# Where the low parts of the FFN's Gelu tiles are subtracted: GpSimd or VectorE

**Trace summary.** The page is one execution under the profiler, slowest core; times in us unless marked ns, Lnnn a source line. Parts: engine busy times, 40 slices in busy tenths (PEclk is TensorE's granted clock), DMA queues, the critical chain, the costliest instruction groups (busy, mean ns, idle before and its releaser), DMA issues.

```text
span 2557.5 us, 42181 instructions
## 1 busy us (share of the span) xinstructions
PE 2285.1 (89%) x15654; PEld 2128.8 (83%) x15654; DVE 2056.7 (80%) x3393; ACT 1516.2 (59%) x2669; POOL 1318.8 (52%) x1442
## 2 busy tenths in 40 slices
PE   0035999999999999999999999999999999999997
PEld 0034899999999999989999999999999999999887
DVE  8857788888888888888888888888888888888742
ACT  7023466666666666666666666666666666666654
POOL 7022455555555554555555554555555554555333
PEclk9987899999999999999999999999999999999998
DMA  6201101111110101111110101111110101111100
GB/s 200 70 5 37 39 30 34 42 42 42 42 42 22 42 30 34 42 42 42 42 42 22 42 30 34 42 42 42 42 42 22 41 30 34 42 42 38 38 22 9
DMA packets 44977, 103.66 MB, mean 41 GB/s; under 512 B 4320, under 2 KB 21344, under 8 KB 44768
## 3 DMA queue, kind: packets, MB, share of 16 engines
q1 hardware_dynamic: 41600, 89.37, 10.9%
q10 hardware_dynamic: 3168, 11.54, 1.4%
HBM read 88.31 MB, written 12.58 MB: 39 GB/s over the span
## 4 chain that ended last, share of the span: by engine, by line
DVE 31%; PE 29%; POOL 21%; issue 10%; ACT 8%; DMA 1%; ACTq 0%; DVEq 0%; SPq 0%; POOLq 0%
PE bank L1347 29%; POOL hb L569 9%; POOL ha L569 2%; DVE t L1131 2%; DVE kk L1175 2%; DVE e L1104 2%; POOL x L551 2%; POOL Vt L511 2%; ACT L658 2%; DVE sw L1095 2%; POOL kk L561 1%; DVE e L1121 1%; POOL e L534 1%; DVE x L1187 1%; DVE hx L1204 1%
## 5 line engine op out<-in xcount | busy, mean ns | idle before, releaser
L569 POOL TENSOR_TENSOR ha<-gt,ha 128x256 fp32r<-128x256 f32 x512 | 435.3, 859 | 625.3 <-ACT gt L810 393.6
L1347 PE MATMUL bank<-hb,W_h 128*128 128x256 f32 x4096 | 551.3, 289 | 13.6 <-POOL hb L569 13.6
L1347 PE MATMUL bank<-ha,W_h 128*128 128x256 f32 x4096 | 552.3, 287 | 9.0 <-POOL ha L569 9.0
L1347 PEld LDWEIGHTS bank<-hb,W_h 128*128 128x128 f32 x4096 | 511.1, 189 | 32.1 <-POOL hb L569 20.1
L1347 PEld LDWEIGHTS bank<-ha,W_h 128*128 128x128 f32 x4096 | 514.5, 188 | 20.1 <-POOL ha L569 15.2
L658 ACT ACT_TABLE_LOAD x324 | 415.7, 1283 | 7.0 <-PE bank L1347 1.2
L1347 PE MATMUL bank<-hx,W 128*128 128x256 f32 x2048 | 312.4, 295 | 15.4 <-DVE gt L1209 10.2
L810 ACT ACTIVATE gt<-bank,prm 128x256 f32<-128x256 f32 x512 | 244.9, 478 | 125.8 <-POOL hb L569 92.6
L1347 PEld LDWEIGHTS bank<-hx,W 128*128 128x128 f32 x2048 | 271.4, 191 | 32.7 <-DVE gt L1209 16.2
L1347 PE MATMUL bank<-xn,wcs 128*128 128x256 f32 x1024 | 247.8, 385 | 13.5 <-DMA wcs<-w_cs 8.1
L569 POOL TENSOR_TENSOR hb<-gt,hb 128x256 fp32r<-128x256 f32 x256 | 245.8, 989 | 16.3 <-ACT gt L810 16.2
(11 more groups left out here) (219 smaller groups left out, 4035.4 us busy)
## 6 DMA issues: line engine op xcount, KB each, us to landing
wcs<-w_cs SPq DMA_DIRECT2D x128, 512.0 KB, 3.8
st<-h ACTq DMA_DIRECT2D x16, 512.0 KB, 3.5
out<-hres SPq DMA_DIRECT2D x32, 256.0 KB, 4.1
cin<-c_in SPq DMA_DIRECT2D x33, 128.0 KB, 2.1
pq<-tpq SPq DMA_DIRECT2D x32, 128.0 KB, 2.2
st<-w ACTq DMA_DIRECT2D x6, 512.0 KB, 4.3
tpq<-tg_b SPq DMA_DIRECT2D x4, 512.0 KB, 4.0
tpq<-tg SPq DMA_DIRECT2D x4, 512.0 KB, 4.0
```

Of the source, the lines that this page charges most:

```text
L569: eng.tensor_tensor(split_to(u, 1), gt[:, u % 2], split_to(u, 0), ALU.subtract).then_inc(*c_pool.step(f"l{u}"))
L1347: return eng.matmul(out_, w, x, start=start, stop=stop, **kws)
```

**Starting point.**

| what | value |
|---|---|
| median of 3 runs | 2562.31 us (2562.01 to 2565.26) |
| the profiled execution's own time | 2559.49 us |
| its span in the trace | 2557.5 us |
| mean granted TensorE clock | 0.983 |
| PE busy | 2285.1 us, 89% |
| DVE busy | 2056.7 us, 80% |
| ACT busy | 1516.2 us, 59% |
| POOL busy | 1318.8 us, 52% |
| chain that ended last | DVE 31%, PE 29%, POOL 21%, issue 10%, ACT 8% |

**Reference program.**

```python
h = _L0_tok_ref(log_dt, inv_A_real, A_imag, B_ri, x, 256)         # S4D kernel, (32, 256, 256)
h = _layernorm(h + _L0_attn_ref(h, ...))                          # RWKV time mix and channel mix
h = _layernorm(h + _L0_ffn_ref(h, ...))

def _L0_ffn_ref(x, ...):                                          # weights are small integers
    h = silu(tlin(x, w1, w1_s)) * tlin(x, w2, w2_s)               # 256 -> 1024
    h = gelu(tlin(h, h1, h1_s), approximate=False)                # 1024 -> 1024
    h = gelu(tlin(h, h2, h2_s), approximate=False)                # 1024 -> 1024
    return tlin(h, w3, w3_s)                                      # 1024 -> 256
```

**Patch.** The 16 subtractions of tiles 8 to 23 move from GpSimd's list to VectorE's, at the places shown, and the waits for them move to VectorE's semaphore line. The subtractions of the gate tiles 0 to 7 stay on GpSimd. No operation, shape or type is altered.

```diff
--- before.py
+++ after.py
@@ -210,9 +210,9 @@
         def gt_free(eng, n, u):
 
             if u >= 2:
-                after(eng, c_pool, f"l{u - 2}", n)
+                after(eng, c_pool if u < 10 else c_vec, f"l{u - 2}", n)
             else:
-                after(eng, c_pool, f"l{22 + u}", n - 1)
+                after(eng, c_vec, f"l{22 + u}", n - 1)
 
         lnA = t3[:].rearrange("p l t -> p (l t)")
         hs1, rs1 = lnA[:, 0:TOK], lnA[:, TOK:2 * TOK]
@@ -258,12 +258,13 @@
         b_vec = Line(sem("b_vec"), ["xc", "nt", "nv", "ny", "xn", "xg0", "xg1", "r0", "r1"]
                      + [s for i in range(4) for s in (f"k{2*i}", f"k{2*i+1}", f"q{i}")]
                      + ["rv", "x2", "xc3", "nt3", "nv3", "ny3", "h", "hi", "lo"])
-        c_pool = Line(sem("c_pool"), [f"l{u}" for u in range(24)])
+        c_pool = Line(sem("c_pool"), [f"l{u}" for u in range(8)])
         c_pe = Line(sem("c_pe"), ["w0", "w1"] + [s for m in range(2, 8) for s in (f"w{m}", f"k{m-2}")] + ["k6", "k7"]
                     + ["h20", "h21", "h22", "y0", "y1", "y2", "h23"] + [f"y{m}" for m in range(3, 8)])
         c_act = Line(sem("c_act"), [f"s{m}" for m in range(8)] + [s for l in (1, 2) for m in range(8)
                                                                    for s in (f"i{l}{m}", f"g{l}{m}")])
-        c_vec = Line(sem("c_vec"), [s for m in range(8) for s in (f"g{m}", f"i{m}")] + ["y0", "y1"])
+        c_vec = Line(sem("c_vec"), [s for m in range(8) for s in (f"g{m}", f"i{m}")] + [f"l{u}" for u in range(8, 24)]
+                     + ["y0", "y1"])
         d_pool = Line(sem("d_pool"), ["sum", "sum_sq"])
         d_pe = Line(sem("d_pe"), ["mean", "var"])
         d_act = Line(sem("d_act"), ["sq", "lnv", "rstd"])
@@ -562,10 +563,7 @@
 
             def c_low(n, u):
 
-                if u < 8:
-                    after(eng, c_vec, f"i{u}", n)
-                else:
-                    after(eng, c_act, f"g{u // 8}{u % 8}", n)
+                after(eng, c_vec, f"i{u}", n)
                 eng.tensor_tensor(split_to(u, 1), gt[:, u % 2], split_to(u, 0), ALU.subtract).then_inc(*c_pool.step(f"l{u}"))
 
             def d_sum(n, p):
@@ -625,7 +623,6 @@
                 if A and more(n):
                     g_re(n + 1, 0)
                     g_im(n + 1, 0)
-                lows(n, 8, 16)
                 if A:
                     a_d2(*a)
                 if B:
@@ -633,13 +630,10 @@
                 if A and more(n):
                     g_re(n + 1, 1)
                     g_im(n + 1, 1)
-                lows(n, 16, 18)
                 if B:
                     b_sum3(*b)
-                lows(n, 18, 19)
                 if B:
                     b_sum_sq3(*b)
-                lows(n, 19, 24)
 
             straight(stages)
 
@@ -1219,6 +1213,11 @@
                     after(eng, c_pe, "y7", n - 1)
                 eng.tensor_copy(split_to(u, 0), gt[:, u % 2]).then_inc(*c_vec.step(f"i{u}"))
 
+            def c_low(n, u):
+
+                after(eng, c_act, f"g{u // 8}{u % 8}", n)
+                eng.tensor_tensor(split_to(u, 1), gt[:, u % 2], split_to(u, 0), ALU.subtract).then_inc(*c_vec.step(f"l{u}"))
+
             def c_res(n, p):
                 after(eng, c_pe, "y7", n)
                 for h in range(CT):
@@ -1262,6 +1261,11 @@
                         for m in tiles:
                             c_gate(n - 2, m)
 
+                def lows(*tiles):
+                    if Cc:
+                        for u in tiles:
+                            c_low(n - 2, u)
+
                 gates(0)
                 if B:
                     wkv_res(*b)
@@ -1293,12 +1297,15 @@
                     g_re(n + 1, 0)
                 if A:
                     a_mix(n, 0)
+                lows(8, 9)
                 if A and more(n):
                     g_im(n + 1, 0)
                 if A:
                     a_mix(n, 1)
+                lows(10, 11)
                 if A:
                     a_mix(n, 2)
+                lows(12, 13, 14, 15)
                 if A:
                     wkv_max(*a)
                 if B:
@@ -1315,20 +1322,25 @@
                     b_relu(n - 1, 3)
                 if A:
                     wkv_aa(*a)
+                lows(16, 17)
                 if B:
                     b_res(*b)
                 if A and more(n):
                     g_im(n + 1, 1)
+                lows(18)
                 if A:
                     wkv_num1(*a)
                 if B:
                     b_center3(*b)
                 if A:
                     wkv_num2(*a)
+                lows(19)
+                lows(20, 21)
                 if A:
                     wkv_rec(n, 0)
                 if B:
                     b_out(*b)
+                lows(22, 23)
                 if A:
                     wkv_rec(n, 1)
                 if Cc:
@@ -1531,7 +1543,7 @@
                         for j in range(2) for c in range(FT) for part in range(2)]
                 for q, (o, w, x, c) in enumerate(todo[:-1]):
                     if i == 0 and q < 2 * FT and q % 2 == 0:
-                        after(eng, c_pool, f"l{8 + c}", n)
+                        after(eng, c_vec, f"l{8 + c}", n)
                     if q == 2 * FT and between:
                         between()
                     mm(o, w, x, q == 0, False, skip_group_check=True)
@@ -1544,7 +1556,7 @@
 
             def c_y(n, m, lows):
 
-                after(eng, c_pool, f"l{16 + m}", n)
+                after(eng, c_vec, f"l{16 + m}", n)
                 todo = [(bank[S_G][:, h * TOK:(h + 1) * TOK], W_3[:, m, h * P:(h + 1) * P], ha[:, m % 3, part])
                         for h in range(CT) for part in range(2)]
                 if m == 0:
```

**Forecast.** No engine alone bounds the 72.0 us chunk, but a chain through TensorE, GpSimd and VectorE. A 0.7 us first-layer loss less 0.4 us second-layer gain is +0.3 us per chunk, times 30, +9 us: 2571 us, range 2525 to 2612.

**Outcome.** The edit cost 3.4% of the run time.

| | before | changed kernel |
|---|---|---|
| median | 2562.16 us (2560.71 to 2565.26, 4 runs) | 2650.23 us (2648.09 to 2655.39, 4 runs) |
| ratio, 95% interval | | 1.0345 (1.0326 to 1.0364) |
| profiled execution, its span | 2559.49 us, 2557.5 us | 2655.39 us, 2653.3 us |
| mean granted TensorE clock | 0.983 | 0.972 |

The account below looks back on a forecast made before the run.

Parts of the forecast that it names:

- The new rows cost 0.42 us each: On VectorE, the 16 added subtractions take 0.42 us each, 6.7 us more work per chunk.
- Second layer gives 0.4 us per chunk: In the second hidden layer, the moved rows, an earlier rstd and less stretching together gain 0.4 us per chunk.
- First layer: relief: First hidden layer: VectorE rows unstretched by GpSimd regain about 4 us against 3.4 us of new rows and 0.3 us of waits.
- The relu pair is 1.7 us late: First layer: the second relu pair, behind all eight new VectorE rows, comes about 1.7 us later; TensorE gives back part.
- The fourth product is 0.7 us late: Channel mix on TensorE: third weight reload and fourth product come 0.7 us late, and VectorE waits for this product.
- The way to the other side: TensorE's slack swallows the late relu pair; earlier rstd and uncontended VectorE give 0.8 us per chunk, 2538 us; chance faster 0.37.

**Why the prediction was wrong.**

The main cause of the 88 us is one stretch of each chunk, in the first hidden layer. The eight subtractions put into VectorE's order make its e rows (the first rows on the max scan's result) begin 2.3 us later. In addition GpSimd, rid of its subtractions, starts its 128x512 row kw - mw at the same moment as the e rows, so that these take 1.58 us each, where they take 0.48 us alone and took 0.83 us in before. VectorE's second relu pair, which reads a channel-mix product out of PSUM, comes 4.1 us late for it, and so does what stands behind it. TensorE, whose third channel-mix product waits for that pair, idles 2.62 us in every chunk. A chunk took 72.0 us in before; it takes 74.3 us where the clock holds behind this idle time, with the chain on VectorE, and 75.8 to 77.5 us in the 17 of 28 chunks where the clock then falls to the lower of its two levels. Over the profiled executions that is about 64 us of lateness and 31 us of the clock. Taking only the clash away (kw - mw after the e rows) brings the kernel from 2650 to 2592.7 us, which is 58 of the 88 us: no clock is lost, and a chunk takes 73.2 us. Cutting GpSimd's rows into halves, so that the e rows pass them sooner, did as much, 2590.14 us. The 29 us that stay with kw - mw later are about 1.2 us per chunk: GpSimd's row begins that much later than in before, behind the e rows that the eight new rows make late. How much of it is the wait that this fix itself puts on GpSimd is not shown.

Point by point (places are counted from the start of TensorE's gate tiles in the chunk):

- **The new rows cost 0.42 us each, 6.7 us per chunk.** Measured 0.44 us in the first layer and 0.49 in the second, 7.4 us per chunk. Right but for a small term.
- **Second layer gives 0.4 us per chunk.** With the second layer's rows alone on VectorE the kernel took 2562.3 us, ratio 0.9993 (0.9983 to 1.0002): nothing. The layernorm's rstd row on VectorE, which the forecast had 0.85 us earlier, came 0.4 us earlier, 62.45 against 62.83 us. But the end of a chunk hangs on TensorE's own order from the product for the third layernorm's variance on: that product came at 59.45 and 59.42 us, ScalarE's first Silu of the next chunk at 69.48 and 69.45 us. The forecast followed VectorE and the last Gelu and did not ask what TensorE still has to do by then. That the rows of tiles 19 to 21 fit into VectorE's wait for rstd was right: of 2.39 us of wait, 0.15 us was left.
- **First layer: relief (VectorE's rows no longer stretched by GpSimd) takes back nearly all of 3.4 us.** This is the step that failed. Relief was put at 4 us, as if VectorE would run alone from now on. (By its own terms, 3.4 and 0.3 us less 4, the Vr row, which takes GpSimd's product Vt, would even come 0.3 us early; the forecast had it 0.3 us late.) GpSimd's next three rows were waiting behind the subtractions, and the last wait of the first of them is the scan on VectorE. They came to stand beside the e rows, the copy and what follows. The e rows and the copy took 4.1 us together, against 2.4 us in before: 1.7 us more, not less. The Vr row came 1.8 us late, not 0.3.
- **The relu pair is 1.7 us late, and TensorE's slack takes up part.** It was 4.1 us late. TensorE had no slack for it: it came to the third product 37.8 us into the chunk in both kernels, went straight on in before, and idled 2.62 us in the changed one. With the pair moved ahead of the scan, at equal work, this idle time went and 37 us with it, most of them the clock's.
- **The fourth product is 0.7 us late, and VectorE waits for it.** In two chunks it was 4.3 and 2.8 us late. The 1.5 us between the two is the clock: after the same idle time eight matmuls took 3.55 us at a granted clock of 0.76 over seven us, and 1.99 us at 1.00. No term of the sum stood for this. Where the clock held, the chain did not run over this product at all but over VectorE's own rows.
- **The way to the other side, the late relu pair swallowed and VectorE uncontended, 2538 us.** VectorE was not uncontended where it counted, and the pair was not swallowed. No kernel here with the first layer's rows on VectorE had a median below 2590 us.

The two fixes, the relu pair ahead and kw - mw later, gave 37 and 58 us alone and 31 us together, so they are not two separate shares. Each takes away the same wait of TensorE and the drops of the clock behind it, and together they push GpSimd's three rows back until VectorE waits 107.2 us in all for the Vt product. The mean clock agrees with the share of the clock: 0.972 over 2653 us is 149 us at the lower level, 0.983 over 2557 us is 87 us, and the 62 us between them cost, at half speed, at most 31.

**What to carry to other kernels.**

When work leaves an engine, write down what that engine will do in the time that it gains, and beside which rows of the others: a rival for a shared path that used to come late may now come at the worst moment. When rows go into another engine's list, count them against every consumer further down in that list, not only against its own idle time; here the same eight rows cost nothing in the second layer and, with the clash and the late relu pair, the whole loss in the first. Idle time of TensorE can cost more than itself: behind 2.6 us of it, 17 of 28 chunks lost another 1.5 us or more to the lower clock.

**What the runs showed of the hardware.**

- In this stretch the VectorE rows with two SBUF inputs, and also a small copy, end just after the GpSimd row beside them, whatever their own size. In the changed kernel the e rows end about 0.3 us after GpSimd's rows (the pair at 1442.81, the GpSimd row at 1442.53 us), and a copy of 64 columns, 0.22 us alone, takes 1.07 us and ends at 1443.80, 0.1 us after the Vt row. Rows of half the length on GpSimd bring the e row from 1.58 to about 1.0 us; the elements are the same, which speaks against a bandwidth that is split over the time of overlap. The Trainium skill, "SBUF — State Buffer", section "SBUF: two separate sides", calls the pair of ports that the two engines share "an exclusive lock, not a bandwidth split", held for a whole instruction by the one that starts first. On the length the traces agree: that of the neighbour's row sets the loss. On who starts first they are mixed: the e rows' record begins 0.04 us ahead of GpSimd's row, and still they are the ones held up.
- The loss can fall on GpSimd too. A little later in the same chunk VectorE's scan begins 0.16 us ahead of GpSimd's second Vt product and keeps its 1.35 us, while GpSimd's row takes 2.04 us, against 1.06 us earlier in the chunk:

```profile
1446.62 1.35 DVE L1089 TENSOR_TENSOR_SCAN sw<-e 128x576 f32<-128x576 f32 x1
1446.78 2.04 POOL L517 TENSOR_TENSOR Vt<-pq 128x512 f32<-128x512 f32 x1 [3.06 <-DVE Vr L1025]
```

- Relu rows that read PSUM and one SBUF tile are not stretched: 0.47 us beside GpSimd's rows and without.
- An idle time of 2.62 us of TensorE was followed by the lower clock in 17 of 28 chunks and not in the other 11. With 1.21 us of idle time in its place the mean clock was 0.981, near that of before, 0.983.
